# Attention over image positions, one core: the layout of g's stationary halves, and the shift rows' DMAs

## The chip, the cores and the metric

The kernel runs on one core of one Trainium2 chip. The metric is the device time of one execution in microseconds (us). Lower is better.

## What is computed

The program has two layers; the change lies in the first. For each of four images, x has n = 4096 positions of 128 channels:

```
f = x Wq   g = x Wk   hv = x Wv            (16, 16 and 128 columns)
scores[n, m] = f[n] . g[m]
beta = softmax(scores, axis = n)           (for each m over all n)
att[c, m] = sum over n of hv[n, c] beta[n, m]
y = gamma * att + x                        (att reshaped as it lies)
```

The second layer (a running softmax attention, a choice of experts, the experts and their sum) follows; nothing of it is touched.

## The kernel before, in words

The program runs in stages, one after another: `prepare`, `project` (f, g and hv into scratch memory), `pairs` (the attention of layer 0, here called the pair stage), `prefix`, `choose`, `experts`, `combine`. f and g are held as three rounded parts each, which makes 48 rows for a product over 16 columns.

In the pair stage the 4 x 4096 columns m are cut into 16 blocks of 1024. For one block the program walks over all 4096 positions n in 32 steps of 128: 8 groups (`gi`) of 4 steps (`s`). A step does on each engine:

- PE: two `score` matmuls (L487, 50 rows of the array each, one in the upper and one in the lower half of the rows, one for each 512 columns of the block), then two `reach` matmuls for a later block (L469, 48 rows each, below), then four records of `weigh` (L492, float32, 128 rows), which add hv times the exponentials of the step before to `att`.
- ACT: one exponential of 128 x 1024 scores (L579).
- DVE: one maximum over the 1024 columns of what `reach` made (L613), and shares of the normalisation of the block before.
- POOL: sums of the exponentials.

The softmax needs a shift for each column m. `reach` computes the scores the other way round, with m on the partitions: its stationary operand is a tile of 128 columns of g, from `g_half` (four tiles, 512 columns, are a half of a block), its moving operand is f. `side` receives it, DVE takes the maximum, and after four chunks of f the tile's maxima are known. It runs 9 tiles (`LEAD`) ahead: 9 tiles are done before the first block, the others one step at a time beside the blocks; the last 9 groups have none. `shift_parts` turns a half's maxima into `shifts[h]`, 128 partitions x 2 parts x 4 tiles. `land_shifts` (SP) then writes these as two rows of `g_cols` (rows 48 and 49 of each half of the array; f has two rows of ones there), so that `score` yields scores minus shift.

In `g_half` before, tile t is the columns t, t+4, t+8, ...: the stationary operand is read with a step of four float32. The shift row of a part then is 128 x 4 values in the order in which `shifts` holds them, partition by partition.

All these transfers are issued by SP, one queue, in an order written out by hand (`run` under `@block.sync`). At the place that matters here, SP waits until the last step of group 6 has been weighed, and then issues: f_tiles (two DMAs, L397) and hv_tiles (L399) for the next block's group 0, `g_half` (two, L393), and the shift rows of the next block's second half (`land_shifts(k, i, 1)`, L407). The shift rows of the first half are issued four groups earlier. PE waits at the start of each block for `g_loaded` and for `shift_landed[0]` and `shift_landed[1]`.

Of the kernel before, what the change touches and what calls it, by code (L numbers as in the profile page):

```python
# [20 lines left out]
F32R = mybir.dt.float32r  # L21

P = 128
BANK = 512
PARTS = 3
DMA = 16


def plain(ap):

    return ap.bitcast(F32)
# [259 lines left out]
def pairs(p):  # L291
# [3 lines left out]
    nc, B, C, N, R, KR = p.nc, p.B, p.C, p.N, PARTS * p.D, p.KR  # L295
# [10 lines left out]
    SET = GROUPS // 2  # L306
# [4 lines left out]
    ROWS = (slice(0, R), slice(UPPER, UPPER + R))  # L311
    ROWS_SHIFTED = (slice(0, KR), slice(UPPER, UPPER + KR))
    BANKS = (slice(0, BANK), slice(BANK, M))
    with ExitStack() as ctx:
        sb = lambda n, s, dt=F32: ctx.enter_context(nc.sbuf_tensor(n, s, dt))
        ps = lambda n, s: ctx.enter_context(nc.psum_tensor(n, s, F32))
        f_all = [sb(f"f_all{i}", [P, HALF_N], F32R) for i in range(2)]
        g_cols = [sb(f"g_cols{i}", [P, BANK], F32R) for i in range(2)]
        f_tiles = [sb(f"f_tiles{i}", [P, GROUP * P], F32R) for i in range(2)]
        hv_tiles = [sb(f"hv_tiles{i}", [P, GROUP * P]) for i in range(2)]  # L320
        g_half = [sb(f"g_half{i}", [P, P, SET], F32R) for i in range(2)]
        probs = [sb(f"probs{i}", [P, M]) for i in range(GROUP)]
        pair_sum = sb("pair_sum", [P, M])
        sums = [sb(f"sums{i}", [P, M]) for i in range(2)]
# [5 lines left out]
        shifts = [sb(f"shifts{i}", [P, 2, SET]) for i in range(2)]  # L330
# [9 lines left out]
        shift_landed = [p.sem(f"shift_landed{i}") for i in range(2)]  # L340
# [9 lines left out]
        def image(k):  # L350
            return k // PER_IMAGE

        def first_column(k):
            return (k % PER_IMAGE) * M

        def each_block(engine, run):

            run(0, 0, 0)
            run(1, 1, 0)
            with engine.Fori(1, BLOCKS // 2 - 1) as pair:  # L360
                run(2 * pair, 0, pair)
                run(2 * pair + 1, 1, pair)
            run(BLOCKS - 2, 0, BLOCKS // 2 - 1)
            run(BLOCKS - 1, 1, BLOCKS // 2 - 1)

        def is_from(k, block):

            return isinstance(k, int) and k >= block

        def has_passed(k, block):  # L370

            return not isinstance(k, int) or k >= block

        def has_side(k, gi):

            return not isinstance(k, int) or k * GROUPS + gi + LEAD < TILES
# [3 lines left out]
        @block.sync  # L380
        def _(sp):
            def load_f(first, i):
                for h in range(2):
                    sp.dma_start(plain(f_all[i][ROWS[h], :]), p.f_d[0:R, bass.ds(first + h * HALF_N, HALF_N)]).then_inc(f_loaded[i], DMA)

            def load_g(first, i):
                for h in range(2):
                    sp.dma_start(plain(g_cols[i][ROWS[h], :]), p.g_d[:, bass.ds(first + h * BANK, BANK)]).then_inc(g_loaded[i], DMA)

            def load_g_half(first, j):  # L390
                source = p.g_d[:, bass.ds(first, BANK)].rearrange("r (q t) -> r q t", t=SET)
                for h in range(2):
                    sp.dma_start(plain(g_half[j][ROWS[h]]), source).then_inc(g_half_loaded[j], DMA)  # L393

            def load_tiles(first, slot):
                for h in range(2):
                    sp.dma_start(plain(f_tiles[slot][ROWS_SHIFTED[h], :]),  # L397
                                 p.f_d[:, bass.ds(first, GROUP * P)]).then_inc(tiles_loaded[slot], DMA)
                sp.dma_start(hv_tiles[slot][:], p.hv_d[:, bass.ds(first, GROUP * P)]).then_inc(tiles_loaded[slot], DMA)  # L399

            def land_shifts(k, i, h):

                sp.wait_ge(shift_step, 2 * (2 * k + h) + 2)
                for part in range(2):
                    row = h * UPPER + R + part
                    target = g_cols[i][row:row + 1, :].rearrange("o (q t) -> o q t", t=SET)
                    sp.dma_start(plain(target), shifts[h][:, part, :]).then_inc(shift_landed[h], DMA)  # L407

            def store_y(k, i):
                at = sp.snap(image(k) * (P * N) + first_column(k))  # L410
                target = p.y_d[bass.ds(at, P * N)].rearrange("(p n) -> p n", p=P)[:, 0:M]
                sp.wait_ge(y_ready, k + 1)
                sp.dma_start(target, y_out[i][:]).then_inc(y_stored[i], DMA)

            load_g_half(0, 0)
            load_f(0, 0)
            load_g_half(BANK, 1)
            load_f(image(1) * N, 1)
            load_g(0, 0)
            sp.wait_ge(side_full, SET * CHUNKS)  # L420
            load_g_half(2 * BANK, 0)
            land_shifts(0, 0, 0)

            def run(k, i, pair):
                for gi in range(GROUPS):
                    slot = gi % 2
                    g = k * GROUPS + gi
                    tiles_at = sp.snap(image(k) * N + gi * (GROUP * P))
                    if has_passed(k, 1) or gi >= 2:
                        sp.wait_ge(weighed, (g - 1) * GROUP)  # L430
                    load_tiles(tiles_at, slot)
                    if gi % SET == 0 and has_side(k, gi + SET - 1):
                        half = 2 * k + 3 + gi // SET
                        half_at = sp.snap(half * BANK)
                        sp.wait_ge(side_full, (half - 1) * (SET * CHUNKS))
                        load_g_half(half_at, (3 + gi // SET) % 2)
                    if gi == 0:
                        land_shifts(k, i, 1)
                    if gi == 1 and not is_from(k, BLOCKS - 1):
                        g_at = sp.snap((k + 1) * M)  # L440
                        if has_passed(k, 1):
                            sp.wait_ge(scored, k * STEPS)
                        load_g(g_at, 1 - i)
                    if gi == 2 and not is_from(k, BLOCKS - 2):
                        f_at = sp.snap(image(k + 2) * N)
                        sp.wait_ge(side_full, (k + 1) * (GROUPS * CHUNKS))
                        load_f(f_at, i)
                    if gi == 3:
                        x_at = sp.snap(first_column(k))
                        if has_passed(k, 2):  # L450
                            sp.wait_ge(y_ready, k - 1)
                        sp.dma_start(x_res[i][:], x_v[image(k), :, bass.ds(x_at, M)]).then_inc(x_res_loaded[i], DMA)
                        if has_passed(k, 2):
                            store_y(k - 2, i)
                    if gi == SET and not is_from(k, BLOCKS - 1):
                        land_shifts(k + 1, 1 - i, 0)

            each_block(sp, run)
            store_y(BLOCKS - 2, 0)
            store_y(BLOCKS - 1, 1)  # L460
            for i in range(2):
                sp.wait_ge(y_stored[i], DMA * (BLOCKS // 2 + 1))

        @block.tensor
        def _(pe):
            def reach(target, at, i, c):

                for h in range(2):
                    done = nc.tensor.matmul(target[:, BANKS[h]], g_half[at // SET][ROWS[h], :, at % SET],  # L469
                                            f_all[i][ROWS[h], c * BANK:(c + 1) * BANK], start=True, stop=True)  # L470
                done.then_inc(side_full, 1)

            for tile in range(LEAD):
                i = tile // GROUPS
# [29 lines left out]
            def run(k, i, pair):  # L504
                pe.wait_ge(g_loaded[i], 2 * DMA * (pair + 1))
                for h in range(2):
                    pe.wait_ge(shift_landed[h], 2 * DMA * (k + 1))
                for gi in range(GROUPS):
                    slot = gi % 2
                    g = k * GROUPS + gi  # L510
# [2 lines left out]
                    for s in range(GROUP):  # L513
                        t = g * GROUP + s
# [33 lines left out]
                        else:  # L548
                            ahead()
                            before(0)  # L550
                            before(1)

            each_block(pe, run)
            pe.wait_ge(exped, BLOCKS * STEPS)
            for h in range(2):
# [53 lines left out]
        def _(dve):  # L609
# [5 lines left out]
            def shift_parts(k, h, tile):  # L615

                dve.wait_ge(side_free, (tile + 1) * CHUNKS)
                if has_passed(k, 1):
                    dve.wait_ge(shift_landed[h], 2 * DMA * k)
                nc.vector.tensor_reduce(plain(max_parts[:, :, 0]), part_max[h][:], AX.X, ALU.max, negate=True)  # L620
                nc.vector.tensor_reduce(max_parts[:, :, 1], part_max[h][:], AX.X, ALU.max).then_inc(shift_step, 1)
                dve.wait_ge(shift_step, 2 * (2 * k + h) + 1)
                nc.vector.tensor_reduce(shifts[h][:, 0, :], plain(max_parts[:, :, 1:2]), AX.X, ALU.max, negate=True)
                nc.vector.tensor_reduce(shifts[h][:, 1, :], plain(max_parts[:]), AX.X, ALU.add).then_inc(shift_step, 1)
# [1231 lines left out]
```

## Time and profile before

| | |
|---|---|
| time, median of 3 runs | 3040.92 us (3037.8 to 3048.56) |
| profiled execution, its own time | 3034.17 us |
| its span | 3032.4 us |
| PE busy | 2727.5 us (90%) |
| DVE busy | 2100.4 us (69%) |
| pair stage | about 138 us to 1540 us of the span |
| granted TensorE clock, mean | 0.922 |

Busy is the time in which an engine runs instructions, idle time is given with the one that ended it. A busy PE is not PE at its peak: the ends of matmuls are modelled and reach into the next one, so a step is read by starts, not by ends.

### The profile page before, as it was taken

What the parts mean: (1) busy time and instruction counts of PE and PEld (TensorE: products, weight loads), DVE (VectorE), ACT (ScalarE), POOL (GpSimd) and SP (SyncE); (2) the same over time, 40 slices, a digit from 0 to 9 for tenths busy, and PEclk for the clock granted to TensorE, in tenths of its full rate; (3) what the DMA queues carried; (4) which work ended last, traced back from release to release, by engine and by line L of the source; (5) the groups of instructions that cost most, each with busy time, mean ns of one, the idle gap of its engine ahead of it and who ended that gap; (6) DMA issues with size and microseconds to landing.
All of it is one profiled execution on the core that took longest, in us unless ns stands there. A gap on an engine that the chain in (4) does not pass through costs nothing. (4 is left out here: it accounts for less than half of the span.)

```text
span 3032.4 us, 39094 instructions
## 1 busy us (share of the span) xinstructions
PE 2727.5 (90%) x11725; PEld 1622.8 (54%) x11725; DVE 2100.4 (69%) x2949; ACT 1300.8 (43%) x2278; POOL 1399.3 (46%) x675
## 2 busy tenths in 40 slices
PE   8789999999999999999958999999999999855677
PEld 4334444444444444444326777777777777733457
DVE  7776667766666666776338888888788888567413
ACT  3123433434344344343425665665565565423220
POOL 0036666666666666666634344454344344222102
PEclk9879999999999999999977999999999999766795
DMA  5622222222222222222210010010000000041287
GB/s 168 168 59 66 63 69 78 73 73 75 75 75 75 65 69 72 73 73 63 64 55 18 21 31 22 21 31 21 21 25 26 21 22 28 11 136 35 98 298 225
DMA packets 189218, 209.16 MB, mean 69 GB/s; under 512 B 22048, under 2 KB 122912, under 8 KB 187424
## 3 DMA queue, kind: packets, MB, share of 16 engines
q1 hardware_dynamic: 164944, 187.63, 21.7%
q10 hardware_dynamic: 24208, 20.72, 2.2%
q8 instruction: 34, 0.56, 0.1%
q14 instruction: 32, 0.26, 0.0%
HBM read 168.05 MB, written 40.11 MB: 69 GB/s over the span
## 5 line engine op out<-in xcount | busy, mean ns | idle before, releaser
L492 PE MATMUL att<-probs,hv_tiles 128*128 128x512 f32 x2048 | 1019.6, 619 | 0.0
L579 ACT ACTIVATE probs<-scores 128x1024 f32<-128x1024 f32 x512 | 524.5, 1024 | 863.7 <-PE scores L487 863.7
L613 DVE TENSOR_REDUCE part_max<-side 128x1 f32<-128x1024 f32 x494 | 604.2, 1223 | 419.0 <-PE side L469 419.0
L492 PEld LDWEIGHTS att<-probs,hv_tiles 128*128 128x128 f32 x2048 | 347.5, 189 | 373.3 <-issue 372.4
L602 POOL TENSOR_TENSOR sums<-sums,probs 128x1024 f32<-128x1024 f32 x224 | 527.9, 2357 | 21.9 <-ACT probs L579 0.5
L605 POOL TENSOR_TENSOR sums<-sums,pair_sum 128x1024 f32<-128x1024 f32 x128 | 301.6, 2356 | 442.4 <-DVE pair_sum L631 442.4
L1063 POOL TENSOR_TENSOR v_sb<-v_sb,e_tok 128x1024 f32<-128x1024 f32 x64 | 121.4, 1897 | 513.7 <-ACT e_tok L1012 513.7
L1058 POOL TENSOR_TENSOR kq<-k_sb,q_all 128x1024 f32<-128x1024 f32 x128 | 308.5, 2420 | 48.1 <-ACT k_sb L975 47.8
L487 PEld LDWEIGHTS scores<-g_cols,f_tiles 50*128 50x128 f32 x1024 | 95.6, 183 | 390.9 <-issue 367.0
L487 PE MATMUL scores<-g_cols,f_tiles 50*128 50x512 f32 x1024 | 258.4, 501 | 2.1 <-DVE part_max L613 1.4
L469 PE MATMUL side<-f_all,g_half 48*128 48x512 f32 x988 | 211.9, 425 | 23.6 <-DMA f_all<-f_scratch 16.4
L859 PE MATMUL a_ps<-r_parts,spread_r 16*128 16x128 f32 x1024 | 148.9, 286 | 67.9 <-DVE mat L1115 62.0
L631 DVE TENSOR_TENSOR pair_sum<-probs 128x1024 f32<-128x1024 f32 x128 | 155.2, 1212 | 64.4 <-ACT probs L579 64.4
L1115 DVE TENSOR_TENSOR mat<-a_ps,tri 128x512 f32<-128x512 f32 x256 | 164.7, 682 | 40.7 <-PE a_ps L859 39.7
L859 PEld LDWEIGHTS a_ps<-r_parts,spread_r 16*128 16x128 f32 x1024 | 130.8, 196 | 107.5 <-issue 47.1
L469 PEld LDWEIGHTS side<-f_all,g_half 48*128 48x128 f32 x988 | 154.1, 309 | 45.6 <-issue 18.3
L975 ACT ACTIVATE k_sb<-k_ps 128x512 f32<-128x512 f32 x256 | 139.1, 595 | 90.8 <-PE k_ps L836 90.8
L895 PE MATMUL k_ps<-mat,v_sb 128*128 128x136 f32 x1024 | 175.4, 327 | 0.0
L1109 DVE TENSOR_REDUCE s_tok<-kq 128x8 f32<-128x1024 f32 x128 | 154.4, 1207 | 23.6 <-POOL kq L1058 23.6
L895 PE MATMUL even_ps<-mat,v_sb 128*128 128x136 f32 x1024 | 167.3, 323 | 0.0
L895 PEld LDWEIGHTS k_ps<-mat,v_sb 128*128 128x128 f32 x1024 | 157.1, 227 | 9.6 <-issue 0.2
L991 ACT ACTIVATE v_sb<-v_sb,e_tok 128x128 f32<-128x128 f32 x512 | 155.7, 389 | 0.0
(182 smaller groups left out, 3820.0 us busy)
## 6 DMA issues: line engine op xcount, KB each, us to landing
hv_tiles<-hv_scratch SPq DMA_DIRECT2D x128, 256.0 KB
w_sb<-in_L_ffn_weight SPq DMA_DIRECT2D x32, 1024.0 KB, 8.3
f_tiles<-f_scratch SPq DMA_DIRECT2D x256, 100.0 KB
f_all<-f_scratch SPq DMA_DIRECT2D x32, 384.0 KB, 6.5
xin<-in_x SPq DMA_DIRECT2D x32, 256.0 KB, 3.2
hv_scratch<-hv ACTq DMA_DIRECT2D x32, 256.0 KB, 3.7
x_res<-in_x SPq DMA_DIRECT2D x16, 512.0 KB, 5.0
y_scratch<-y_out SPq DMA_DIRECT2D x16, 512.0 KB, 5.6
```

Of the source, the lines that this page charges most:

```text
L469: done = nc.tensor.matmul(target[:, BANKS[h]], g_half[at // SET][ROWS[h], :, at % SET], f_all[i][ROWS[h], c * BANK:(c + 1) * BANK], start= ...
L487: done = nc.tensor.matmul(scores[:, BANKS[h]], f_tiles[slot][ROWS_SHIFTED[h], s * P:(s + 1) * P], g_cols[i][ROWS_SHIFTED[h], :], start=Tru ...
L492: done = nc.tensor.matmul(att[i][:, BANKS[h]], hv_tiles[slot][:, s * P:(s + 1) * P], probs[s][:, BANKS[h]], start=first, stop=final)
L579: nc.scalar.activation(probs[s][:], scores[:], ACT.Exp).then_inc(exped, 1)
L602: nc.gpsimd.tensor_tensor(sums[i][:], sums[i][:], probs[s][:], ALU.add).then_inc(summed, 1)
L605: nc.gpsimd.tensor_tensor(sums[i][:], sums[i][:], pair_sum[:], ALU.add).then_inc(summed, 1)
L613: nc.vector.tensor_reduce(part_max[at // SET][:, at % SET, c:c + 1], source[:], AX.X, ALU.max).then_inc(side_free, 1)
L859: done = nc.tensor.matmul(a_ps[half][:, j, :], spread_r[:, half * HALF + j, :], r_parts[:, tt * P:(tt + 1) * P], start=True, stop=True)
L895: done = nc.tensor.matmul(bank[:, 0:W], v_sb[i][:, tt, h * D:(h + 1) * D], mat[tt % 2][:, h, :], start=h == 0, stop=opens and h == H - 1)
L991: done = nc.scalar.activation(head, head, ACT.Copy, scale=e_tok[:, tt, h:h + 1])
L1058: nc.gpsimd.tensor_tensor(kq[tt][:], k_sb[tt][:], q_all[:], ALU.mult).then_inc(S["kq_made"], 1)
L1115: done = nc.vector.tensor_tensor(mat[tt % 2][:, half * HALF:(half + 1) * HALF, 0:P], a_ps[half][:], tri[:].unsqueeze(1).to_broadcast([P, H ...
```

## The change

Tile t of a half is now 128 neighbouring columns, 128t to 128t+127. `g_half` holds them one after another, so that the stationary operand is read without a step. The load of `g_half` (L393) moves the same 48 x 512 values, row by row. A shift row of a part now lies as 4 x 128 values, tile by tile; a DMA that writes it would have to step over partitions in its last dimension, so each tile's 128 values get a DMA of their own: 8 DMAs of 128 values for each half where there were 2 of 512. The two places that wait for `shift_landed` count 8 DMAs instead of 2.

```diff
-        g_half = [sb(f"g_half{i}", [P, P, SET], F32R) for i in range(2)]
+        g_half = [sb(f"g_half{i}", [P, SET, P], F32R) for i in range(2)]
...
-                source = p.g_d[:, bass.ds(first, BANK)].rearrange("r (q t) -> r q t", t=SET)
+                source = p.g_d[:, bass.ds(first, BANK)].rearrange("r (t q) -> r t q", t=SET)
...
                 sp.wait_ge(shift_step, 2 * (2 * k + h) + 2)
                 for part in range(2):
                     row = h * UPPER + R + part
-                    target = g_cols[i][row:row + 1, :].rearrange("o (q t) -> o q t", t=SET)
-                    sp.dma_start(plain(target), shifts[h][:, part, :]).then_inc(shift_landed[h], DMA)
+                    for t in range(SET):
+                        target = g_cols[i][row:row + 1, t * P:(t + 1) * P]
+                        sp.dma_start(plain(target), shifts[h][:, part, t:t + 1]).then_inc(shift_landed[h], DMA)
...
-                    done = nc.tensor.matmul(target[:, BANKS[h]], g_half[at // SET][ROWS[h], :, at % SET],
+                    done = nc.tensor.matmul(target[:, BANKS[h]], g_half[at // SET][ROWS[h], at % SET, :],
...
-                    pe.wait_ge(shift_landed[h], 2 * DMA * (k + 1))
+                    pe.wait_ge(shift_landed[h], 2 * SET * DMA * (k + 1))
...
-                    dve.wait_ge(shift_landed[h], 2 * DMA * k)
+                    dve.wait_ge(shift_landed[h], 2 * SET * DMA * k)
```

On SP's queue, at the top of the loop over blocks (the loads for group 0, the next `g_half`, the shift rows, then the loads for group 1), stood before:

```order
L397 DMA f_tiles<-f_scratch 50x512 x2
L399 DMA hv_tiles<-hv_scratch 128x512
L435 ISA
L393 ISA
L393 DMA g_half<-g_scratch 48x512 x2
L403 ISA
L407 DMA g_cols<-shifts 1x128x4 x2
L430 REGISTER_ALU
L397 ISA
L397 DMA f_tiles<-f_scratch 50x512 x2
```

And the same place now (ISA rows are waits and register work; lines are shifted by one below L407):

```order
L397 DMA f_tiles<-f_scratch 50x512 x2
L399 DMA hv_tiles<-hv_scratch 128x512
L436 ISA
L393 ISA
L393 DMA g_half<-g_scratch 48x512 x2
L403 ISA
L408 DMA g_cols<-shifts 1x128x1 x8
L431 REGISTER_ALU
L397 ISA
L397 DMA f_tiles<-f_scratch 50x512 x2
```

Nothing changed its place; the shift rows take eight rows of the queue instead of two, behind the same five loads. On PE, at the start of a block, stands before and after, but for the line numbers:

```order
L492 MATMUL att<-probs,hv_tiles 128x512 x2
L487 MATMUL scores<-g_cols,f_tiles 128x512 [waits tiles_loaded0,shift_landed1,exped,shift_landed0,g_loaded1]
L487 MATMUL scores<-g_cols,f_tiles 128x512
L469 MATMUL side<-f_all,g_half 128x512 [waits side_free,f_loaded0]
L469 MATMUL side<-f_all,g_half 128x512
L492 MATMUL att<-probs,hv_tiles 128x512 x2
```

The first score of a block is what waits for the shift rows, and everything of PE stands behind it.

## Rows read from the trace of the kernel before

**Rows 1.** Page, costliest groups: DVE's maxima and what they wait for.
```profile
L613 DVE TENSOR_REDUCE part_max<-side 128x1 f32<-128x1024 f32 x494 | 604.2, 1223 | 419.0 <-PE side L469 419.0
```

**Rows 2.** Stretches, one block: length, busy us of PE, PEld, DVE, ACT, POOL, PEclk.
```profile
266.70:351.80 85.10, 85.10 (x261) 35.96 (x260) 58.30 (x65) 33.89 (x34) 54.22 (x23) 1.00 0.25 67
```

**Rows 3.** Timeline of PE, one step and the next block's start: start us, duration.
```profile
604.47 0.51 PE L487 MATMUL scores<-g_cols,f_tiles 50*128 50x512 f32 x2
604.81 0.40 PE L469 MATMUL side<-f_all,g_half 48*128 48x512 f32 x2
605.14 1.99 PE L492 MATMUL att<-probs,hv_tiles 128*128 128x512 f32 x4
607.05 0.50 PE L487 MATMUL scores<-g_cols,f_tiles 50*128 50x512 f32 x2
607.39 0.40 PE L469 MATMUL side<-f_all,g_half 48*128 48x512 f32 x2
```

**Rows 4.** Timeline of the weight loads at the same place.
```profile
607.05 0.19 PEld L487 LDWEIGHTS scores<-g_cols,f_tiles 50*128 50x128 f32 x2 [0.76 <-issue]
607.16 0.31 PEld L469 LDWEIGHTS side<-f_all,g_half 48*128 48x128 f32 x2
```

**Rows 5.** Weight loads by line: duration ns min/median/max, and the count in the blocks.
```profile
L487 PEld LDWEIGHTS scores<-g_cols,f_tiles x828: 182/183/183, 300.2 to 1398.5; 50*128 50x128 f32 x166
L469 PEld LDWEIGHTS side<-f_all,g_half x828: 305/309/312, 300.3 to 1398.6; 48*128 48x128 f32 x166
...
L469 PEld LDWEIGHTS side<-f_all,g_half x952: 305/309/337, 181.8 to 1445.0; 48*128 48x128 f32 x191
```

**Rows 6.** Timeline of the weight loads where the sums take `side`.
```profile
618.00 0.31 PEld L469 LDWEIGHTS side<-f_all,g_half 48*128 48x128 f32 x2 [0.76 <-ACT sums_total L565]
...
619.94 0.31 PEld L469 LDWEIGHTS side<-f_all,g_half 48*128 48x128 f32 x2 [0.15 <-DVE part_max L613]
```

**Rows 7.** Timeline of SP's issues ahead of the same block start.
```profile
601.02 0.78 SPq L393 DMA_DIRECT2D g_half<-g_scratch  x2
601.95 1.13 SPq L407 DMA_DIRECT2D g_cols<-shifts  x2
609.88 0.30 SPq L397 DMA_DIRECT2D f_tiles<-f_scratch  x1
```

**Rows 8.** Single issues behind a shift row's DMA (0.1 us windows).
```profile
602.48 0.60 SPq L407 DMA_DIRECT2D g_cols<-shifts  x1
...
159.06 0.60 SPq L407 DMA_DIRECT2D g_cols<-shifts  x1
```

**Rows 9.** L407, issue to landing: before the blocks, then in blocks.
```profile
DMA to landing us min/median/max: 1.9/2.0/2.0
...
DMA to landing us min/median/max: 2.0/2.6/3.1
```

**Rows 10.** Block 0: SP's issue of the second half's shift rows, first score.
```profile
177.07 1.12 SPq L407 DMA_DIRECT2D g_cols<-shifts  x2
...
181.63 0.79 PE L487 MATMUL scores<-g_cols,f_tiles 50*128 50x512 f32 x2 [1.45 <-DVE part_max L613]
```

**Rows 11.** Other issues in a row: SP's loads, then the fourth of four ACT stores.
```profile
133.36 0.89 SPq L384 DMA_DIRECT2D f_all<-f_scratch  x2
134.29 0.89 SPq L388 DMA_DIRECT2D g_cols<-g_scratch  x2
...
2963.62 1.32 ACTq L1732 DMA_DIRECT2D expert_scratch<-out_all  x1
```

**Rows 12.** The clock: a gap in the prefix stage, the stretch behind it, a step at half clock.
```profile
1690.65 1.08 PE L859 MATMUL a_ps<-r_parts,spread_r 16*128 16x128 f32 x8 [1.79 <-DVE mat L1115]
...
1692.00:1695.40 3.40, 3.40 (x17) 3.15 (x15) 3.40 (x5) 0.30 (x2) 1.91 (x1) 0.50 0.02 5
...
183.54 0.79 PE L487 MATMUL scores<-g_cols,f_tiles 50*128 50x512 f32 x2 [0.69 <-ACT probs L579]
...
188.62 0.79 PE L487 MATMUL scores<-g_cols,f_tiles 50*128 50x512 f32 x2
```

## The prediction

> **What bounds the kernel now.** The chain that ended last tells only of the end of the program, so I read the pair stage by stretches. A block lasts 85.1 us and PE is busy in all of it, at the full clock, while DVE has 58.3 us, ACT 33.9 and POOL 54.2 [rows 2]. DVE waits for PE, not the reverse: before its maxima it sat idle 419.0 us, all of it until `reach` had filled `side` [rows 1]. So time is won or lost only where PE's own sequence gets shorter or where PE is made to wait. The timeline of one step shows the sequence: score starts at 604.47, reach at 604.81, weigh at 605.14, the next score at 607.05, which is a step of 2.58 us [rows 3]. That next score is the first of a block, it starts no later than any other, so the wait for the shift rows costs nothing today.
>
> The change touches two things: the weight load of reach (shorter), and the number of DMAs between SP's release and the block's first score (8 for 2). They are summed separately.
>
> **Gain: the weight load of reach.** Reach's load takes 309 ns at the median with a step of four values, score's 183 ns without one, with two rows more [rows 5]. Both read 128 columns, so I take 183 for reach after the change: 0.126 us less per load. How much of it is on PE's path? Score's load starts at 607.05 and reach's at 607.16 [rows 4], so a load without a step occupies the path 0.11 us. Reach's matmul starts at 607.39 [rows 3], 0.23 us after its load began. With the shorter load its weights would be in at 607.16 + 0.11 = 607.27. But score's matmul stands in between: its 512 columns start when its own weights are in, at 607.16, and take 512 / 2.4 GHz = 0.213 us, to 607.37. Reach uses the same rows of the array and cannot stream before. So the start moves from 607.39 to 607.37, and the gain is 0.016 us, not 0.12. There are 952 / 2 = 476 such steps [rows 5]: 476 x 0.016 = 7.6 us.
>
> The load is bare only where `side` comes free late: once in a block after the sums have used it (618.00, waited 0.76 for ACT) and one step on (619.94, waited 0.15 for DVE) [rows 6]. There the whole 0.12 shows, the second time because the maximum ahead of it ends 0.12 earlier. 15 blocks x 0.24 = 3.6 us. Before block 0, DVE's maxima set the pace, and nothing is won. At the end of the stage there is no reach. Gain: 11.2 us. Its bounds are 0 (if score's matmul ends as late as 607.39) and 476 x 0.12 + 3.6 = 61 us (if score's matmul does not hold reach back).
>
> Here a rule of the Trainium skill speaks for the upper end. TensorE: Matmul & The Clock Gate, section Back-to-back issue gap, says that in a stream of weight loads and matmuls the spacing at 512 columns is about 131 ns, less than the columns take at full clock. By it score would be through at about 607.29, and the gain would be near 476 x 0.10 = 48 us (an estimate from that page). This trace speaks against it: weigh's four records occupy 607.05 - 605.14 = 1.91 us, 0.48 each, and none comes faster than its columns allow [rows 3].
>
> **Loss: the shift rows land later.** Ahead of a block start SP issues g_half at 601.02 and the two shift DMAs at 601.95, then is idle until 609.88 [rows 7]. The first shift DMA starts at 601.95, the second at 602.48, and its issue takes 0.60 us [rows 8]; the same 0.60 stands before block 0 [rows 8]. The first issue is shorter (0.53 to the next start), each one behind another shift DMA is 0.60 plus 0.04 between issues: I take 0.64 us for each further one. None of the other engines' work moves it. Eight starts then lie at 601.95, 602.48, 603.12, ... and the eighth at 601.95 + 0.53 + 6 x 0.64 = 606.32. Each has 128 pieces as before, of 4 bytes instead of 16; I count it the same, since nothing in the trace shows a DMA from 128 partitions into one with 4-byte pieces.
>
> From issue to landing such a DMA needs 2.0 us where the queue is empty and 2.6 at the median in the blocks, behind the loads [rows 9]. The eighth is issued 4.5 us after the last load, so I take 2.0, and it lands at 608.3. The score must then be released: its wait stands with register work behind it on PE's queue, for which I add 0.25 us, an estimate between nothing and a step's share. The block starts at 608.57 instead of 607.05 [rows 3]: a stall of 1.5 us. With 2.6 us to landing it would be 2.1. It repeats at 15 block starts: 22.5 us. The time is not given back: PE is the bound, and what DVE, ACT and POOL catch up meanwhile was idle time already.
>
> Block 0: the first of these DMAs is issued at 177.07, the score starts at 181.63 [rows 10]; 177.07 + 4.37 + 2.0 + 0.25 = 183.7, a stall of 2.1 us. Sum of stalls: 24.6 us.
>
> The other eight DMAs of a block, of the first half, are issued four groups ahead of need, some 40 us, and are hidden. Behind both sets stands the next group's f_tiles: SP would be done at 606.32 + 0.60 = 606.9 and the next issue waits for PE until 609.88 anyway [rows 7], so no load is late. If that cover were gone (issues of over 1 us each), f_tiles would be late as well.
>
> The Trainium skill advises against the change too: DMA: Bandwidth & Descriptors, section Rules for kernel authors, says to coalesce small transfers, since under 64 KB they are mostly overhead. Taken as its fixed 2 us per DMA one behind the other (section Anatomy of one DMA) the eight would take 16 us and stall each block by about 11, an estimate from that page. The trace has them overlap: two starts lie 0.53 us apart and both land within about 3 us [rows 8, 9].
>
> **Possible loss: the clock.** PE has no gap in a block today. In the prefix stage a gap of 1.79 us on PE is followed by a stretch of 3.4 us at a granted clock of 0.50, which is 1.2 GHz [rows 12]. A stall of 1.5 us could do the same here, though PE is denser around it. A step at half clock took 188.62 - 183.54 = 5.08 us [rows 12] against 2.58, so 3.4 us at half clock do 0.67 steps instead of 1.32 and cost 1.7 us. I count two or three of the 16 stalls: 4 us. Bounds: 0 and 16 x 1.7 = 27 us.
>
> **Sum.** -11.2 + 24.6 + 4 = +17.4 us. The profiled execution took 3034.17 us, so it would take 3051.6. The median of the runs is 3040.92, 6.8 above it; the forecast for a median is 3040.92 + 17.4 = 3058 us.
>
> **Rivals.**
>
> 1. The issues are faster than I think. SP's loads of 48 rows follow each other at 0.89 / 2 plus the pause, 0.46 us [rows 11]. At that pace the eighth starts at 605.2, lands at 607.2, and the stall is 0.4 us: 15 x 0.4 + 1 = 7 us, which is less than the gain, and the result is -4, 3037 us. The sign turns where the stall is 11.2 / 16 = 0.7 us, that is at 0.51 us per issue. Against it: both 0.60 [rows 8] come from this very DMA with a second one like it ahead. For it: the pieces are smaller. Chance 0.18, a third of it beyond -9.
>
> 2. Score's matmul doesn't hide the load, so the gain is 61 us: -61 + 24.6 = -36, 3005 us. It is the rule quoted above; against it stands that 607.37 and 607.39 agree so closely. Chance 0.06.
>
> 3. The queue fills up. The fourth of four ACT stores took 1.32 us to issue [rows 11]. If from the third on the issues took about 1.1 us, the eighth would start 7.4 us after the first and the stall would be 4.5 us: 15 x 4.5 + 5 = 73 us, +62 in sum, 3103 us. Against it: those are larger transfers to memory. Chance 0.10.
>
> 4. The clock falls at nearly every stall: 24.6 + 25 - 11.2 = +38, 3079 us. Chance 0.12.
>
> 5. The change does nothing that can be measured, gain and loss both near zero or equal. Chance 0.04.
>
> The forecast has 0.50, with a range of its own of 3046 to 3070.
>
> **How the numbers follow.** A measurement of this kernel can tell about 0.3%, 9 us, from no change. Faster by more: rival 2 and a third of rival 1, with a little of rival 5, 0.13. Within: the rest of rival 1, rival 5 and the low edge of the forecast, 0.18. Slower: 0.69. The range leaves out rival 2 and rival 3 and takes in the others: 3032 to 3088.
>
> **What would show it.** In the profile after: reach's weight load at 183 ns; the distance from score to reach 0.32 instead of 0.34 us and a step of 2.56; eight L408 issues 0.64 apart; the first score of a block with an idle time before it, ended by the shift rows, of 1.3 to 2.1 us; a block of about 86 us against 85.1; the granted clock at 1.00 in most of the blocks and 0.50 for 3.4 us behind a few block starts. The prediction is wrong if no score waits for shift rows (rival 1), if a step shortens by 0.1 us (rival 2), if the last L408 issues take over 1 us (rival 3), or if the mean clock of a block falls to 0.96 or so (rival 4).

## The result, and the profile after

The changed kernel is slower: 3070.75 us at the median of 11 runs (3054.03 to 3083.08) against 3039.4 (3025.28 to 3048.56), a ratio of 1.0101 with a 95% interval of 1.0078 to 1.0125. That is +31 us where +17 was forecast; the time lies in the stated range (3032 to 3088) and just outside the 3046 to 3070 that the forecast gave itself.

The profiled execution has a span of 3067.6 us against 3032.4. The stage can be compared by its last matmuls, those that spread the sums (below: the last sum). First and last start, after the change (before it the last one started at 1538.3):

```profile
L502 PE MATMUL side<-sums,ones x64: 592/592/697, 278.9 to 1568.0; 128*128 128x512 f32 x64
```

So the pair stage is 29.7 us longer, 0.4 of it ahead of the stage. The other 5.5 us of the 35.2 by which the spans differ lie behind it, in code that is the same.

Two blocks as in [rows 2] and one with a fall of the clock (length, busy us of PE, PEld, DVE, ACT, POOL, PEclk, DMA share, GB/s):

```profile
357.30:443.80 86.50, 84.92 (x262) 32.06 (x262) 58.42 (x64) 33.95 (x34) 54.11 (x24) 1.00 0.27 72
443.80:530.30 86.50, 84.93 (x260) 32.02 (x260) 58.43 (x64) 33.95 (x34) 54.22 (x24) 1.00 0.27 72
703.80:791.90 88.10, 86.54 (x260) 32.44 (x260) 58.42 (x64) 33.95 (x34) 53.83 (x24) 0.98 0.26 70
```

A block takes 86.5 us instead of 85.1, and PE now has 1.6 us in it without work. The timeline of PE, a step, the stall, and the next block's first step, against [rows 3]:

```profile
439.54 0.51 PE L488 MATMUL scores<-g_cols,f_tiles 50*128 50x512 f32 x2
439.88 0.41 PE L470 MATMUL side<-f_all,g_half 48*128 48x512 f32 x2
440.22 1.98 PE L493 MATMUL att<-probs,hv_tiles 128*128 128x512 f32 x4
443.78 0.50 PE L488 MATMUL scores<-g_cols,f_tiles 50*128 50x512 f32 x2 [1.58 <-DMA g_cols<-shifts]
444.11 0.39 PE L470 MATMUL side<-f_all,g_half 48*128 48x512 f32 x2
```

From 439.54 to 443.78 are 4.24 us; a step is 2.58, so the wait is 1.66. From score to reach are 0.33 to 0.34 us, as before. SP's issues ahead of it, against [rows 7], and the first and the last of the eight alone, against [rows 8]:

```profile
435.44 0.36 SPq L399 DMA_DIRECT2D hv_tiles<-hv_scratch  x1
436.09 0.78 SPq L393 DMA_DIRECT2D g_half<-g_scratch  x2
437.02 4.98 SPq L408 DMA_DIRECT2D g_cols<-shifts  x8
446.60 0.69 SPq L397 DMA_DIRECT2D f_tiles<-f_scratch  x2
...
437.02 0.47 SPq L408 DMA_DIRECT2D g_cols<-shifts  x1
...
441.40 0.60 SPq L408 DMA_DIRECT2D g_cols<-shifts  x1
```

The eighth is issued 4.38 us after the first, and the score starts 2.38 us after that: the trace has its landing at 443.44, 2.04 us after the issue, and the score 0.34 us later. At one block start, the sixth, a single issue of the eight took longer:

```profile
697.80 1.02 SPq L408 DMA_DIRECT2D g_cols<-shifts  x1
```

The wait there was 2.1 us. Three of the kernels below (the eight DMAs alone, the shift rows ahead of `g_half`, the twelve DMAs) have one such issue before the same block, of 1.98, 1.64 and 2.01 us; no run shows why.

L408 from issue to landing in the blocks, and the weight load of reach, against [rows 9] and [rows 5]:

```profile
DMA to landing us min/median/max: 2.0/2.1/3.2
...
L470 PEld LDWEIGHTS side<-f_all,g_half x952: 182/186/335, 184.5 to 1474.0; 48*128 48x128 f32 x191
```

The load did get shorter, from 309 to 186 ns, and a step did not. What PE waited for in all its blocks (in total, times, longest):

```profile
PE scores L488 <- DMA g_cols<-shifts: 23.4, 13, 3.8
PE scores L488 <- issue: 2.6, 3, 1.0
```

That is 16 waits: 15 block starts and block 0, whose wait is the longest (3.8). In the kernel before, no such row exists. The third part of the loss is the clock. Four stretches of 3.4 us in the blocks, each a little behind a block start (columns as above):

```profile
705.10:708.50 3.40, 3.40 (x8) 0.97 (x6) 0.70 (x1) 0.35 (x2) 0.00 (x0) 0.50 0.00 0
1053.30:1056.70 3.40, 3.40 (x8) 1.25 (x7) 0.70 (x2) 0.81 (x1) 0.00 (x0) 0.50 0.07 19
1227.40:1230.80 3.40, 3.40 (x6) 1.16 (x6) 0.89 (x1) 0.46 (x1) 0.30 (x1) 0.50 0.00 0
1316.10:1319.50 3.40, 3.40 (x8) 1.25 (x7) 0.69 (x2) 0.74 (x1) 0.00 (x0) 0.50 0.07 17
```

The granted clock there is 0.50, which is 1.2 GHz instead of 2.4; before the change it was 1.00 from 190 us, in block 0, to the end of the stage.

### The profile page after: what moved, and what is told of

The parts are those of the page before. It is cut to its first block and busy times, and to the rows that moved or that the text cites. A ratio compares the mean times of both kernels' runs of the same rounds, so it can differ in the third digit from the quotient of the medians.

```text
span 3067.6 us, 39292 instructions
## 1 busy us (share of the span) xinstructions
PE 2739.5 (89%) x11725; PEld 1575.4 (51%) x11725; DVE 2108.1 (69%) x2949; ACT 1301.7 (42%) x2278; POOL 1397.5 (46%) x675
## 5 line engine op out<-in xcount | busy, mean ns | idle before, releaser
L896 PE MATMUL even_ps<-mat,v_sb 128*128 128x136 f32 x1024 | 174.5, 332 | 0.0
L896 PEld LDWEIGHTS even_ps<-mat,v_sb 128*128 128x128 f32 x1024 | 158.6, 233 | 6.1
```

The lines of the kernel that those rows point to most:

```text
L896: done = nc.tensor.matmul(bank[:, 0:W], v_sb[i][:, tt, h * D:(h + 1) * D], mat[tt % 2][:, h, :], start=h == 0, stop=opens and h == H - 1)
```

## The experiments

Theory A says: in the order score, reach, weigh, reach's weight load was hidden behind score's 512 columns, so that its shortening is worth nothing in a step (a load that nothing hides is called bare); the loss is the issue time of the eight DMAs at each block start, and the clock that falls behind some of these stalls. Theory B says: the shorter load is worth something in every step, and the many small DMAs take it back in the changed kernel. `before` and `after` mean the two kernels. All times are medians, all ratios those to runs of before on the same chip. The pair stages are compared by the last start of the sums' matmul (1538.3 before, 1568.0 after).

### The layout alone

```diff
 # against after; the two waits for shift_landed count 2 DMAs again
-                    for t in range(SET):
-                        target = g_cols[i][row:row + 1, t * P:(t + 1) * P]
-                        sp.dma_start(plain(target), shifts[h][:, part, t:t + 1]).then_inc(shift_landed[h], DMA)
+                    target = g_cols[i][row:row + 1, :].rearrange("o (q t) -> o q t", t=SET)
+                    sp.dma_start(plain(target), shifts[h][:, part, :]).then_inc(shift_landed[h], DMA)
```

> The new layout of g_half alone; the shift rows stay two DMAs of 512 values as before, so their values reach columns in another order than the tiles have (the output is not the reference's; nothing else is left out). Theory A (reach's weight load was hidden behind score's matmul, and the loss is all in the eight DMAs): step from score to score stays at 2.58 us, only the two bare loads of a block get shorter, 15 x 0.24 = 3.6 us, so about 3036 us; no score waits for the shift rows, the clock stays at 1.00 in the blocks. Theory B (the shorter load is worth something in every step, and the many small DMAs eat it up in the changed kernel): a step of 2.56 us, 11 us less than before, about 3028 us.

Measured: 3036.82 us against 3037.05, ratio 1.0001 (0.9978 to 1.0025). No wait for shift rows, the clock 1.00 in all blocks, the last sum at 1536.4, 1.9 us earlier than before. The weight load, and two steps of PE:

```profile
L469 PEld LDWEIGHTS side<-f_all,g_half x830: 182/186/187, 300.7 to 1399.2; 48*128 48x128 f32 x166
...
604.39 0.51 PE L487 MATMUL scores<-g_cols,f_tiles 50*128 50x512 f32 x2
604.73 0.40 PE L469 MATMUL side<-f_all,g_half 48*128 48x512 f32 x2
605.06 1.99 PE L492 MATMUL att<-probs,hv_tiles 128*128 128x512 f32 x4
606.98 0.49 PE L487 MATMUL scores<-g_cols,f_tiles 50*128 50x512 f32 x2
607.31 0.40 PE L469 MATMUL side<-f_all,g_half 48*128 48x512 f32 x2
609.55 0.51 PE L487 MATMUL scores<-g_cols,f_tiles 50*128 50x512 f32 x2
```

Starts at 604.39, 606.98, 609.55: steps of 2.58, with no small DMAs about. B falls. From score to reach the median is 0.338 us in this trace and in the one before, to the nanosecond, though the load is 0.12 us shorter. A block takes 84.90 us against 85.08: the two bare loads give 0.24 back, and the other steps are 0.002 us longer on average, 0.06 in a block. The gain is real in the trace and below what the medians can tell.

### The eight DMAs alone

```diff
 # against after
-        g_half = [sb(f"g_half{i}", [P, SET, P], F32R) for i in range(2)]
+        g_half = [sb(f"g_half{i}", [P, P, SET], F32R) for i in range(2)]
 ...
-                source = p.g_d[:, bass.ds(first, BANK)].rearrange("r (t q) -> r t q", t=SET)
+                source = p.g_d[:, bass.ds(first, BANK)].rearrange("r (q t) -> r q t", t=SET)
 ...
-                    done = nc.tensor.matmul(target[:, BANKS[h]], g_half[at // SET][ROWS[h], at % SET, :],
+                    done = nc.tensor.matmul(target[:, BANKS[h]], g_half[at // SET][ROWS[h], :, at % SET],
```

> The eight DMAs for each half alone, g_half and the stationary operand interleaved by four as before (the shift values reach columns in another order than the tiles have, so the output is not the reference's). Theory A: the whole loss of the changed kernel without its 3.6 us of gain: each block start waits about 1.7 us for the last shift DMA, the clock falls behind some of them, about 3074 us against 3071 for the change. Theory B (the layout itself slows something, for instance the 3 ns by which a step is longer): about 3065 us, less than the changed kernel.

Measured: 3067.29 us, ratio 1.0098 (1.0066 to 1.0131), as much as the whole change; the last sum at 1572.3, 4.3 us behind after. The waits of PE:

```profile
PE scores L488 <- DMA g_cols<-shifts: 24.4, 13, 3.9
PE scores L488 <- issue: 2.8, 3, 1.1
```

Four falls of the clock, at 619.3, 708.1, 970.9 and 1059.6. So the loss is in the DMAs. Of the 4.3 us by which the last sum is later than after, 0.8 stand ahead of the first score and 1.1 in longer waits at the block starts; the 2.4 that are left are the bare loads less the 0.002 us of the other steps, as in the run of the layout alone. The medians (3067.29 and 3070.75) can't order the two kernels; their intervals overlap.

### The shift rows ahead of the next g_half

```diff
 # against after: in run(), gi == 0
+                    if gi == 0:
+                        land_shifts(k, i, 1)
                     if gi % SET == 0 and has_side(k, gi + SET - 1):
 ...
                         load_g_half(half_at, (3 + gi // SET) % 2)
-                    if gi == 0:
-                        land_shifts(k, i, 1)
```

> The changed kernel, but at a block's group 0 SP issues the shift rows ahead of the two g_half loads instead of behind them. Theory A (the stall is the eighth issue's start plus 2.1 us to landing): all eight start 0.93 us earlier, the wait at a block start falls from 1.67 to about 0.75 us, 15 x 0.93 = 14 us, and the clock falls less often (up to 6 us more), about 3053 us. Rival (the wait is set by how the DMA engines work through the small pieces behind the big loads, not by issue time): less than 5 us come back, 3066 us.

Measured: 3040.3 us, ratio 1.0012 (0.9989 to 1.0034); the last sum at 1546.3, 21.7 us earlier than after. SP's issues and the block start:

```profile
432.19 0.36 SPq L399 DMA_DIRECT2D hv_tiles<-hv_scratch  x1
432.70 4.98 SPq L408 DMA_DIRECT2D g_cols<-shifts  x8
437.96 0.81 SPq L393 DMA_DIRECT2D g_half<-g_scratch  x2
...
439.43 0.50 PE L488 MATMUL scores<-g_cols,f_tiles 50*128 50x512 f32 x2 [0.47 <-DMA g_cols<-shifts]
```

The wait at this start, and at the median, is 0.59 us (from start to start 3.17 against 2.58), 1.07 less than after. The issues explain all of it: from hv_tiles to the first of the eight are 0.51 us here and 1.58 after, since the two `g_half` issues and the waits and register work around them are gone from between. The landing is the same (2.01 us against 2.04). Theory A holds, the rival falls. Over the fifteen starts the waits are 13.8 us less (the last start, ahead of which no `g_half` is loaded, gains nothing), block 0 starts 0.7 earlier and has 1.0 less of the half clock with which the stage begins, and no fall of the clock comes, 6.3 us: together the 21.7. Against the expectation of 3053 the median is 13 low. By the stage it would be 3070.75 - 22 = 3049; the rest is the spread of the other stages (below).

### The shift rows as soon as they are made

```diff
 # against after: in run()
+                    if gi == 0 and has_passed(k, 1):
+                        land_shifts(k, i, 1)
                     if has_passed(k, 1) or gi >= 2:
                         sp.wait_ge(weighed, (g - 1) * GROUP)
 ...
-                    if gi == 0:
+                    if gi == 0 and not has_passed(k, 1):
                         land_shifts(k, i, 1)
```

> The changed kernel, but from the second block on SP issues the second half's shift rows as soon as DVE has made them, ahead of its wait for the last weigh of group 6, which lets them start some 5 us earlier; f_tiles, hv_tiles and g_half come behind them, 2 to 3 us later than now. Theory A: no block start waits, the clock stays at 1.00 in the blocks, and what is left is the gain of 3.6 us, less 2 us for block 0, which still waits: about 3038 us, the same as before. Rival (the stall only moves: hv_tiles, now issued 2.3 us later, lands behind the block start): a wait of 0.5 to 1 us for tiles at each start, 3046 to 3053 us.

Measured: 3037.27 us, ratio 0.9993 (0.9975 to 1.0012), the same as before. One block start:

```profile
429.32 4.98 SPq L408 DMA_DIRECT2D g_cols<-shifts  x8
434.62 0.69 SPq L397 DMA_DIRECT2D f_tiles<-f_scratch  x2
435.40 0.36 SPq L399 DMA_DIRECT2D hv_tiles<-hv_scratch  x1
436.06 0.78 SPq L393 DMA_DIRECT2D g_half<-g_scratch  x2
...
439.68 0.49 PE L490 MATMUL scores<-g_cols,f_tiles 50*128 50x512 f32 x2
```

The same eight DMAs, 4.98 us of issue, now end 5.4 us before the block start; hv_tiles is issued 4.3 us before it, and no score waits for it. The blocks take 84.9 us and the clock is 1.00 in all of them from 266 us on. Block 0 alone still waits for the shift rows:

```profile
PE scores L490 <- DMA g_cols<-shifts: 3.9, 1, 3.9
```

The loss was one of place in the queue, not of DMAs as such. This is the best that the change did in these runs, and it does not beat the kernel before: by the medians the two are the same, and in the traces the last sum starts at 1538.9 against 1538.3, because what the bare loads give back goes into the later start of block 0.

### Reach ahead of score, with both layouts

```diff
 # against before, and the same against early_shifts (the shift rows as soon as they are made)
-                        if not (isinstance(t, int) and t == 0):
-                            pe.wait_ge(exped, t)
-                        score(slot, s, i)
+                        def score_now():
+                            if not (isinstance(t, int) and t == 0):
+                                pe.wait_ge(exped, t)
+                            score(slot, s, i)
 ...
                         if gi == 0 and s == 3 and has_passed(k, 1):
+                            score_now()
 ...
                         else:
                             ahead()
+                            score_now()
                             before(0)
                             before(1)
```

In the one step of a block in which the sums take `side`, score stays in front.

> The kernel before (g_half interleaved, two shift DMAs), with PE's order in a step turned round: reach, score, weigh instead of score, reach, weigh. Reach's weight load then follows weigh, whose matmuls hold all rows of the array, and not score. Theory A (the 0.126 us by which the load is longer was hidden behind score's 512 columns): the load is bare, reach's matmul starts 0.23 us after it, and score's shorter load hides; a step is 2.70 us, 476 x 0.12 = 57 us more than before, 3095 us. Rival (the load's step of four costs PE nothing wherever it stands): a step of 2.58 us, 3038 us.

Measured: 3092.4 us, ratio 1.0179 (1.0155 to 1.0202).

> The same order (reach, score, weigh) on the changed kernel with its shift rows issued early, so that no block start waits. Theory A: reach's load without a step is bare for 0.11 us as score's was before, a step is 2.58 us, about 3038 us, and the difference to the run with the interleaved g_half is the gain that the change was to bring, 50 to 60 us. Rival: no difference to that run beyond 5 us.

Measured: 3035.69 us, ratio 0.9982 (0.9962 to 1.0003), 57 us less than with the interleaved g_half. In the traces the last sum starts 50.7 us earlier (1541.7 against 1592.3), with block 0 starting 2.4 later, so from the first score on it is 53. A step with the interleaved tile, matmuls, then loads, then DVE's maximum:

```profile
604.04 0.62 PE L469 MATMUL side<-f_all,g_half 48*128 48x512 f32 x2
604.50 0.39 PE L487 MATMUL scores<-g_cols,f_tiles 50*128 50x512 f32 x2
604.83 1.98 PE L492 MATMUL att<-probs,hv_tiles 128*128 128x512 f32 x4
606.74 0.62 PE L469 MATMUL side<-f_all,g_half 48*128 48x512 f32 x2
...
606.74 0.31 PEld L469 LDWEIGHTS side<-f_all,g_half 48*128 48x128 f32 x2 [0.76 <-DVE part_max L616]
606.95 0.21 PEld L487 LDWEIGHTS scores<-g_cols,f_tiles 50*128 50x128 f32 x2
...
605.09 1.21 DVE L616 TENSOR_REDUCE part_max<-side 128x1 f32<-128x1024 f32 x1
```

And with the contiguous one:

```profile
604.31 0.50 PE L472 MATMUL side<-f_all,g_half 48*128 48x512 f32 x2
604.64 0.40 PE L490 MATMUL scores<-g_cols,f_tiles 50*128 50x512 f32 x2
604.97 1.98 PE L495 MATMUL att<-probs,hv_tiles 128*128 128x512 f32 x4
606.89 0.51 PE L472 MATMUL side<-f_all,g_half 48*128 48x512 f32 x2
```

From reach to score are 0.46 us in the first and 0.33 in the second (0.459 and 0.338 at the median), and the steps are 2.69 to 2.70 and 2.58. DVE, which the row of the load names, had ended its maximum at 606.30, 0.4 us before the load began, so it did not set the step. The shortening that is worth nothing behind score is worth 0.11 to 0.12 us behind weigh: 476 such steps are some 53 us. That shows theory A's first half: what stands in front of the load decides whether its length counts. Why weigh's last matmul, unlike score, doesn't hide the load, no run here shows.

### Twelve DMAs instead of eight

```diff
 # against after
-                for part in range(2):
+                for part in range(3):
 ...
-                        sp.dma_start(plain(target), shifts[h][:, part, t:t + 1]).then_inc(shift_landed[h], DMA)
+                        sp.dma_start(plain(target), shifts[h][:, min(part, 1), t:t + 1]).then_inc(shift_landed[h], DMA)
 ...
-                    pe.wait_ge(shift_landed[h], 2 * SET * DMA * (k + 1))
+                    pe.wait_ge(shift_landed[h], 3 * SET * DMA * (k + 1))
 ...
-                    dve.wait_ge(shift_landed[h], 2 * SET * DMA * k)
+                    dve.wait_ge(shift_landed[h], 3 * SET * DMA * k)
```

> The changed kernel with four more DMAs of the same form behind the eight of each half, written to rows 50 and 114 of g_cols, which nothing reads; the waits count twelve. Theory A (each further DMA puts the landing off by the 0.64 us of its issue): the wait at a block start grows from 1.67 to 1.67 + 4 x 0.64 = 4.2 us, 15 x 2.6 = 39 us, and the clock falls behind most starts, 8 to 12 times more at 1.6 us, so about 3123 us. Rival (the small pieces run in parallel, so that the count hardly matters and the stall is one of latency): a wait of under 2.5 us, below 3085 us. For the clock: if it follows the length of the gap, at least ten of the fifteen starts show a stretch at 0.50 behind them, against four in the changed kernel.

Measured: 3140.27 us, ratio 1.032 (1.0293 to 1.0348); the last sum at 1641.0, 73 us behind after. One block start and two stretches at block starts:

```profile
640.66 0.80 PE L488 MATMUL scores<-g_cols,f_tiles 50*128 50x512 f32 x2 [4.15 <-DMA g_cols<-shifts]
...
640.10:646.90 6.80, 6.24 (x13) 2.41 (x14) 1.33 (x2) 1.56 (x2) 0.00 (x0) 0.50 0.02 3
732.30:739.10 6.80, 5.02 (x10) 1.84 (x10) 1.23 (x1) 1.02 (x1) 0.00 (x0) 0.50 0.02 0
```

The median distance over a block start is 6.83 us, a wait of 4.25, which is 1.67 + 4 x 0.645: the count of issues sets the stall. Of the 73 us, 39.9 at the fifteen starts and 2.4 at block 0 are longer waits. The clock fell at every one of the fifteen starts, and at twelve of them for 6.8 us where 3.4 were expected. That leaves 31 us to the clock, where the expectation had 13 to 19, and explains most of the 17 us by which the time is above it.

## Why the prediction came out as it did

**What bounds the stage: right.** PE was the bound, and everything that changed the length of the stage did so on PE.

**The stall: right, and nearly to size.** Forecast were eight starts over 4.37 us, 2.0 us to landing, 0.25 for the release and a wait of 1.5 us. The trace has 4.38, 2.04 to landing, 0.34 for the release and a wait of 1.66. Summed over the fifteen starts (each distance less its own of before) it is 23.3 us for 22.5, at block 0 about 2.3 for 2.1. Rival 1, an issue at 0.46 us, and rival 3, a queue that fills up, are out: 4-byte pieces are issued at the pace of 16-byte ones, and the last of twelve as fast as the second. The one issue of 1.0 to 2.0 us before the sixth block start is no such filling up, since the ones behind it took 0.60 again. (Rival 3 also had its own sum off: with 1.1 us from the third issue on, the eighth would start 6.9 us after the first, not 7.4.)

**The gain: wrong in its main term.** I had 7.6 us for 476 steps of 0.016 us, because score's matmul was to be through at 607.37 by 512 columns at 2.4 GHz, 0.02 before reach started. The sum of weights and columns, 0.107 + 0.213 = 0.32, left out whatever else two matmuls one behind the other need: with the short load the distance is 0.338, in both orders of PE, and 0.338 stood there before. The term is zero, the case that the prediction had as its lower bound; the layout alone even has the other steps 0.002 us longer, 1.0 us in all, which no run here explains. The mechanism named for it (hidden behind score) was right, as the runs with reach in front show. Rival 2, the load bare in every step, did not come, nor, with it, the spacing of 131 ns that the Trainium skill gives (TensorE: Matmul & The Clock Gate, section Back-to-back issue gap). The prediction argued against that spacing from weigh's records, at 0.48 us each; they start 0.43 apart, the rest of the 1.91 lying ahead of the second and behind the fourth. The closest that 512-column matmuls come of which each holds all of the array (128 rows and 128 columns) is in the prefix stage of the kernel before, for example:

```profile
1640.47 0.40 PE L836 MATMUL v_ps<-w_low,tn_high 128*128 128x512 f32 x1
1640.71 0.39 PE L836 MATMUL k_ps<-w_high,tn_high 128*128 128x512 f32 x1
```

They are 0.24 us apart by these rows and 0.235 at the median of the stage, no less than their columns take (0.213). In the pair stage only the two halves of a score or a reach, on different rows of the array, start closer, 0.003 us apart. The bare loads once a block gave their 3.6 us, as said.

**The clock: the mechanism right, the term short.** Four falls at 1.55 to 1.6 us each are 6.3 us where I had 4. They did not pick the longest stalls: one came behind the stall of 2.1 us, the other three behind stalls of 1.66 to 1.68, as long as most of those behind which the clock stayed. What decides among them stays open.

**The sum by the trace:** 23.3 + 2.3 + 6.3 - 3.7 + 1.0 = 29.2 us, and the pair stage got 29.3 longer after its own start (29.7 - 0.4). Against the forecast of 17.4, 8.5 us come from the gain that was none, 2.3 from the clock and 1.0 from the stall. No two errors cancelled: all three made the forecast too low.

**What the medians can't say.** Behind the pair stage the code is the same in all kernels here, yet its length (span less the last sum) is 1494.1 us in the profile before, 1499.6 after, 1478.9 with the shift rows ahead of g_half, 1510.7 with early ones. What the runs of one kernel differ by, some 25 us, is thus of the size of the effect. Effects of a few us are read here from the stage in the traces, one execution of each kernel, in which the blocks repeat to within 0.1 us where nothing stalls them.

## What to carry to other kernels

A shorter weight load is worth what of it stands bare: look at what streams in front of it, from start to start, before counting it. Here the interleaved tile with score in front of reach was as fast as the contiguous one in either order. A DMA cut in four moved the same bytes (DMA share of a block 0.25 to 0.26 before, 0.27 after), and it cost four issues on its queue. So find the wait that it ends, count the issues from the event that releases the queue to that wait, and if they don't fit, issue them when their data are made instead of where they stand in the list. A stall of PE has a second price in the clock; here it set in at stalls of 1.7 us, though not at each.

## What the runs showed of the hardware

- A weight load of 48 rows and 128 columns took 309 ns with a step of four float32 and 186 without (182 to 187 in the layout alone).
- The length of a load counted by what stood in front of it: behind score (50 rows) nothing of 0.12 us, behind weigh (128 rows) 0.11 to 0.12 of it, 53 us in the stage.
- On SP's queue a DMA from 128 partitions into one row took 0.60 us of issue plus 0.04 behind another of its kind, with 16-byte and with 4-byte pieces, for two, eight and twelve in a row; one issue before the sixth block start took 1.0 to 2.0 us in each of four kernels. The eighth landed 2.04 us after its issue.
- The granted clock against the wait of PE at a block start, fifteen starts in each kernel: none fell where the median wait was 0.6 us (one of the fifteen was 1.6), four where it was 1.7 us (in two kernels), all where it was 4.25 us, then mostly for 6.8 us instead of 3.4. The work around the gap was the same in all four kernels.
